# Mixture-of-experts block: 28 products a tile, the sum over F as a column of W2, and a new order on ScalarE and VectorE

## What was changed

- The high and low halves of the hidden values lie side by side in one buffer, `hl`. One product of 256 columns (high times both) takes the place of two products of 128 and 129 columns for the Gram matrix.
- The four W2 buffers have 130 columns an expert in place of 128, with ones in the last two of the high part. The sum over F comes as column 129 of the product with W2.
- TensorE runs `up` of tile p+2 ahead of `down_lo` of tile p.
- ScalarE: the clip at zero is an operation of its own place in the order (`clipped`); `sum_` of tile p stands between it and the first root of tile p-1. The other operations are reordered, and `scaled` runs one step later.
- VectorE: the second statistics (`bstats2`) run one step later, behind the reciprocal, and ahead of the affine step.
- W1's last rows are loaded into other rooms in the setup.

```diff
-        rl = [kq[:, n * F // 2:(n + 1) * F // 2].bitcast(F16).rearrange("p (c n) -> p c n", c=FC) for n in range(2)]
-        w1h, w1l, w2h, w2l = ([sb(f"{name}_{c}", [P, E * P], F16) for c in range(FC)]
+        WS = P + 2
+        w1h, w1l, w2h, w2l = ([sb(f"{name}_{c}", [P, E * WS], F16) for c in range(FC)]
-        rh = [sb(f"rh{n}", [P, 2 + FC * CH], F16) for n in range(3)]
+        hl = [kq[:, n * F:(n + 1) * F].bitcast(F16) for n in range(2)] + [sb("hl2", [P, 2 * F], F16)[:, :]]
+        hl = [t.rearrange("p (c n t) -> p c n t", c=FC, n=2) for t in hl]
...
+            for c in range(FC):
+                eng.memset(w2h[c][:, :].rearrange("p (e f) -> p e f", f=WS)[:, :, P:], 1.0)
...
                 for c in range(FC):
-                    wh, wl = (chunk(t, j, c) for t in (w2h, w2l))
-                    mm_beside(ps[:, 0:D], rh_own(j, c), wh, c == 0)
-                    mm_beside(ps[:, 0:D], rh_own(j, c), wl)
-                    mm_beside(ps[:, D:D + P + 1], rh_own(j, c), rh_then_one(j, c))
+                    mm_beside(ps[:, 0:D + 1], hl[j % 3][:, c, 0, :], chunk(w2h, j, c, P + 1), c == 0)
+                    mm_beside(ps[:, 0:D], hl[j % 3][:, c, 0, :], chunk(w2l, j, c))
...
                 for c in range(FC):
-                    wh = chunk(w2h, j, c)
-                    mm_beside(ps[:, 0:D], rl[j % 2][:, c, :], wh)
-                    t = mm_beside(ps[:, D + P:D + 2 * P + 1], rl[j % 2][:, c, :], one_then_rh(j, c))
+                    hi, lo = (hl[j % 3][:, c, n, :] for n in range(2))
+                    mm_beside(ps[:, D + 1:D + 1 + 2 * P], hi, hl[j % 3][:, c, :, :])
+                    t = mm_beside(ps[:, 0:D + 1], lo, chunk(w2h, j, c, P + 1))
                 t.then_inc(p_y, 1)
...
                 down_hi(p)
                 if p + 2 < SLOT_TILES:
                     addresses(p + 2)
-                down_lo(p)
                 if p + 2 < SLOT_TILES:
                     up(p + 2)
+                down_lo(p)
...
             def sum_(j):
                 eng.wait_ge(p_y, j + 1)
-                eng.activation(square_mask[j % 2][:, P:P + 1], psY[j % 3][:, D + P:D + P + 1], ACT.Copy, scale=-1.0 / F
+                eng.activation(square_mask[j % 2][:, 0:1], psY[j % 3][:, D:D + 1], ACT.Copy, scale=-1.0 / F
                                ).then_inc(s_hsum, 1)
...
                     relu1(p + 1)
-                if 0 <= p - 1 < SLOT_TILES:
-                    sum_(p - 1)
-                if 0 <= p - 3 < SLOT_TILES:
-                    std2(p - 3)
+                if 0 <= p - 5 < SLOT_TILES - 4:
+                    scaled(p - 5)
                 if 0 <= p - 4 < SLOT_TILES:
                     gate_share(p - 4)
                 if 0 <= p - 2 < SLOT_TILES:
                     relu2(p - 2)
-                if 0 <= p - 4 < SLOT_TILES:
+                if 0 <= p - 3 < SLOT_TILES:
+                    std2(p - 3)
+                if 0 <= p - 1 < SLOT_TILES:
+                    clipped(p - 1)
+                if p < SLOT_TILES:
+                    sum_(p)
+                if p - 4 >= SLOT_TILES - 4:
                     scaled(p - 4)
                 if 0 <= p - 1 < SLOT_TILES:
                     std1(p - 1)
...
                     roots(p)
                 if 0 <= p - 3 < SLOT_TILES:
-                    aggr2(p - 3)
+                    bstats2(p - 3)
                 if 0 <= p - 2 < SLOT_TILES:
                     affine(p - 2)
+                if 0 <= p - 3 < SLOT_TILES:
+                    aggr2(p - 3)
                 if 0 <= p - 1 < SLOT_TILES:
                     square_sums(p - 1)
                 if 0 <= p - 3 < SLOT_TILES:
                     gained(p - 3)
-                if 0 <= p - 2 < SLOT_TILES:
-                    bstats2(p - 2)
```

More of the change, by code:

```diff
@@ L136, in build @@
         w2f = sb("w2f", [P, E * FC, D])
-        w1h, w1l, w2h, w2l = ([sb(f"{name}_{c}", [P, E * P], F16) for c in range(FC)]
+        WS = P + 2
+        w1h, w1l, w2h, w2l = ([sb(f"{name}_{c}", [P, E * WS], F16) for c in range(FC)]
                               for name in ("w1h", "w1l", "w2h", "w2l"))
-        w1_last = [t[:, :].bitcast(F32) for t in w2h + w2l]
         w2_mean = sb("w2_mean", [P, E * D])
@@ L149, in build @@
         c2 = sb("c2", [P, E * D])
+        w1_last = [t[:, n * F:(n + 1) * F] for t in (w2_mean, c2) for n in range(E * D // F)] + [
+            t[:, 0:E * P].bitcast(F32) for t in w2l]
         g2 = sb("g2", [P, E * D])
@@ L216, in build @@
         NZ = 5
-        CH = P + 2
         xsT = [kb_room[:, n * P:(n + 1) * P].bitcast(F16).rearrange("p (h t) -> p h t", h=2) for n in range(NX)]
@@ L259, in cols, with by_expert @@
             return t[:, e_ * F:(e_ + 1) * F]
+        def by_expert(t):
+            return t[:, :].rearrange("p (e f) -> p e f", f=WS)[:, :, 0:P]
         def unit(t, n):
-            return t[n % FC][:, n // FC * H * P:(n // FC + 1) * H * P].rearrange("p (e f) -> p e f", e=H)
+            return by_expert(t[n % FC])[:, n // FC * H:(n // FC + 1) * H, :]
         def unit_in(t, n):
@@ L288, in rooted, with hi_all, lo_all @@
             return p - LAG1 + 1
[L290 to L300, removed]
+        def hi_all(j):
+            return hl[j % 3][:, :, 0, :]
+        def lo_all(j):
+            return hl[j % 3][:, :, 1, :]
         SHARE_AT = 16
@@ L608, in gpsimd @@
                 eng.memset(sd[n][:, :], 1.0)
-            for n in range(3):
-                eng.memset(rh[n][:, 0:2], 1.0)
-                eng.memset(rh[n][:, 2:].rearrange("p (c n) -> p c n", c=FC)[:, :, P:], 1.0)
+            for c in range(FC):
+                eng.memset(w2h[c][:, :].rearrange("p (e f) -> p e f", f=WS)[:, :, P:], 1.0)
             eng.iota(iota_e[:, :, :], [[0, GT], [1, E]], base=0, channel_multiplier=0,
@@ L633, in gpsimd @@
             for n in range(2):
-                eng.affine_select(out=square_mask[n][:, 0:P], in_=ones[:, :], compare_op=ALU.is_equal, fill=0.0,
+                eng.affine_select(out=square_mask[n][:, 1:P + 1], in_=ones[:, :], compare_op=ALU.is_equal, fill=0.0,
                                   base=0, pattern=[[-1, P]], channel_multiplier=1)
@@ L1048, in down_lo, with chunk @@
                 for c in range(FC):
-                    wh = chunk(w2h, j, c)
-                    mm_beside(ps[:, 0:D], rl[j % 2][:, c, :], wh)
-                    t = mm_beside(ps[:, D + P:D + 2 * P + 1], rl[j % 2][:, c, :], one_then_rh(j, c))
+                    hi, lo = (hl[j % 3][:, c, n, :] for n in range(2))
+                    mm_beside(ps[:, D + 1:D + 1 + 2 * P], hi, hl[j % 3][:, c, :, :])
+                    t = mm_beside(ps[:, 0:D + 1], lo, chunk(w2h, j, c, P + 1))
                 t.then_inc(p_y, 1)
-            def chunk(t, j, c):
-                return t[c][:, bass.ds(off[j], P)]
+            def chunk(t, j, c, n=P):
+                return t[c][:, bass.ds(off[j], n)]
             def addresses(j):
-                off[j] = column(eng, regs[j // PACK], j)
+                e_ = (regs[j // PACK] >> (BITS * (j % PACK) + P.bit_length() - 1)) & (E - 1)
+                off[j] = eng.snap(e_ * WS, min_val=0, max_val=(E - 1) * WS)
                 for c in range(FC):
@@ L1062, in addresses @@
                         eng.lower_ap(chunk(t, j, c), for_matmul_weights=True)
-                    for t in (w2h, w2l):
-                        eng.lower_ap(chunk(t, j, c))
+                    eng.lower_ap(chunk(w2h, j, c, P + 1))
+                    eng.lower_ap(chunk(w2l, j, c))
             def shares_turned():
@@ L1214, in square_sum @@
             def square_sum(col, src, room, c):
-                eng.activation(room[c][:, :].rearrange("p (e f) -> p e f", e=E), of_chunk(src, c), ACT.Square,
+                eng.activation(by_expert(room[c]), of_chunk(src, c), ACT.Square,
                                accum_out=ss[:, col * FC + c:col * FC + c + 1]).then_inc(s_ss, 1)
@@ L1342, in relu1 @@
                 eng.wait_ge(p_h, j + 1)
-                eng.activation(rh_all(j), psH[j % 3][:, :].rearrange("p (c n) -> p c n", c=FC), ACT.Relu
+                eng.activation(hi_all(j), psH[j % 3][:, :].rearrange("p (c n) -> p c n", c=FC), ACT.Relu
                                ).then_inc(s_rh, 1)
@@ L1347, in sum_, with clipped, std1 @@
                 eng.wait_ge(p_y, j + 1)
-                eng.activation(square_mask[j % 2][:, P:P + 1], psY[j % 3][:, D + P:D + P + 1], ACT.Copy, scale=-1.0 / F
+                eng.activation(square_mask[j % 2][:, 0:1], psY[j % 3][:, D:D + 1], ACT.Copy, scale=-1.0 / F
                                ).then_inc(s_hsum, 1)
-            def std1(j):
+            def clipped(j):
                 eng.wait_ge(s_s2, j + 1)
                 eng.activation(vv[j % 4][:, :], s2[j % 4][:, :], ACT.Relu).then_inc(s_vv, 1)
+            def std1(j):
                 eng.wait_ge(s_vv, j + 1)
@@ L1871, in r_lo @@
                 eng.wait_ge(s_rh, j + 1)
-                eng.scalar_tensor_tensor(out=rl[j % 2][:, :, :], in0=psH[j % 3][:, :].rearrange("p (c n) -> p c n", c=FC),
```

(3 more changed lines are left out.)

## The program it belongs to

```python
xt = x.reshape(-1, D)                                  # D = 128, F = 512, E = 8, K = 2
probs, idx = jax.lax.top_k(softmax(xt @ Wr + br), K)
h = einsum('td,edf->etf', xt, W1) + b1
h = layernorm(relu(h), g1, be1)                        # over F
y = einsum('etf,efd->etd', h, W2) + b2
y = layernorm(relu(y), g2, be2)                        # over D
out = einsum('te,etd->td', gate, y)
```

## Baseline

| | |
|---|---|
| time, median of 3 runs | 319.47 us (317.53 to 323.76) |
| profiled execution: time, span | 321.46 us, 319.8 us |
| granted clock, mean | 0.847 (1.00 from 200 us to 250 us) |
| PE busy | 259.3 us, 81%, 2818 products; PEld 2818 weight loads |
| DVE, ACT, POOL busy | 72%, 66%, 60% |
| slot loop, first to last ReLU of the hidden values | 145.4 us to 297.9 us, 71 tiles |
| instruction queue q8 | 24 packets, 0.39 MB |

### Profiler output for the unedited kernel

How to read it: one execution, slowest core, us unless ns; L and a number is a source line. 1 busy time by engine, 2 the same in 40 slices (tenths; PEclk the granted TensorE clock), 3 DMA queues, 4 the chain that set the end, 5 groups by cost and what they waited for, 6 DMA issues and landing times.

```text
span 319.8 us, 9189 instructions
## 1 busy us (share of the span) xinstructions
PE 259.3 (81%) x2818; PEld 202.7 (63%) x2818; DVE 231.9 (72%) x1091; ACT 211.8 (66%) x795; POOL 190.5 (60%) x300
## 2 busy tenths in 40 slices
PE   2996839996957564749977999988889998899995
PEld 2464636655454432229967887978788987798631
DVE  1778838543088295658966888798799998789975
ACT  2447536727473686726956898797699997789820
POOL 8403636571707273738466776776767776677660
PEclk9979655577657575858979999999999999999998
DMA  6994762211311321335522233223221764541337
GB/s 178 352 286 145 226 202 67 68 58 42 121 32 58 91 75 60 91 70 135 71 65 58 61 78 61 61 60 68 53 69 43 192 137 125 133 119 37 94 129 240
DMA packets 48668, 34.49 MB, mean 108 GB/s; under 512 B 26870, under 2 KB 42742, under 8 KB 48619
## 3 DMA queue, kind: packets, MB, share of 16 engines
q1 hardware_dynamic: 38972, 22.80, 26.3%
q0 software_dynamic: 6592, 9.00, 10.2%
q10 hardware_dynamic: 3056, 2.11, 2.2%
HBM read 15.11 MB, written 12.02 MB: 85 GB/s over the span
## 4 chain that ended last, share of the span: by engine, by line
PE 40%; ACT 18%; DVE 18%; another core or an unknown queue 14%; issue 7%; DMA 1%; DVEq 1%; ACTq 0%
PE bank L723 22%; PE bank L727 16%; DVE kq L1872 3%; ACT rh L1343 2%; DVE w2f L1639 2%; ACT sd L1355 2%; ACT ex L1173 2%; DVE vo L1877 2%; ACT rg L1370 2%; ACT xt L1196 2%; ACT cx L1375 1%; ACT cxT L1360 1%; DMA wr<-in_L_ffn_Wr 1%; ACT w1l L1215 1%
## 5 line engine op out<-in xcount | busy, mean ns | idle before, releaser
L667 POOL DMA_INDIRECT slot_rows<-pay,pos x64 | 65.3, 1021 | 59.6 <-DVE pay L1745 42.6
L723 PE MATMUL bank<-kb_room,w1h 128*128 128x128 f16 x568 | 57.7, 223 | 0.9 <-issue 0.7
L1343 ACT ACTIVATE rh<-bank 128x512 f16<-128x512 f32 x71 | 41.5, 585 | 24.1 <-remote 12.9
L723 PE MATMUL bank<-kb_room,w1l 128*128 128x128 f16 x284 | 53.0, 223 | 0.6 <-issue 0.6
L727 PE MATMUL bank<-w2h,rh 128*128 x284 | 52.3, 221 | 1.3 <-ACT rh L1343 1.0
L727 PE MATMUL bank<-w2l,rh 128*128 x284 | 52.2, 221 | 0.7 <-issue 0.7
L727 PE MATMUL bank<-rh 128*128 128x129 f16 x284 | 52.2, 222 | 0.5 <-issue 0.5
L681 POOL DMA_INDIRECT answers<-vo,words_of x36 | 35.9, 997 | 24.0 <-ACT vo L1375 21.6
L727 PE MATMUL bank<-w2h,kq 128*128 x284 | 40.8, 223 | 10.5 <-DVE kq L1872 5.5
L1872 DVE SCALAR_TENSOR_TENSOR kq<-bank,rh 128x512 f16<-128x512 f32 x71 | 47.9, 675 | 0.4 <-ACT rh L1343 0.4
L723 PEld LDWEIGHTS bank<-kb_room,w1h 128*128 x568 | 44.8, 100 | 1.3 <-issue 1.3
(11 more groups left out here) (259 smaller groups left out, 647.5 us busy)
## 6 DMA issues: line engine op xcount, KB each, us to landing
x_tok<-in_x SPq DMA_DIRECT2D x8, 256.0 KB, 6.6
w1f<-in_L_ffn_W SPq DMA_DIRECT2D x2, 1024.0 KB, 9.4
pay<-pay SPq DMA_DIRECT2D x8, 256.0 KB
w1f<-answers SPq DMA_DIRECT2D x8, 256.0 KB
w2f<-answers SPq DMA_DIRECT2D x8, 256.0 KB, 3.1
kb_room<-slot_rows SPq DMA_TRANSPOSE x71
words_of<-slot_rows POOLq DMA_DIRECT2D x71, 1.0 KB
w2h<-in_L_ffn_W SPq DMA_DIRECT2D x4, 256.0 KB, 8.2
```

Of the source, the lines that this page charges most:

```text
L667: eng.indirect_dma_start(slot_words, bass.IndirectOffsetOnAxis(ap=pos[:, g % 2, k, i:i + 1], axis=0), pay[g % 2][:, k, i, :].bitcast(U32), ...
L723: return eng.matmul(dst, lhsT, rhs, start=start, stop=stop)
L1343: eng.activation(rh_all(j), psH[j % 3][:, :].rearrange("p (c n) -> p c n", c=FC), ACT.Relu).then_inc(s_rh, 1)
```

## Measured

The kernel now needs 2.3% less time.

| | before | changed |
|---|---|---|
| time, median of 10 runs each | 320.46 us (315.79 to 324.88) | 314.68 us (309.15 to 318.27) |
| ratio, 95% interval | | 0.977 (0.968 to 0.986) |
| profiled execution: time, span | 321.46 us, 319.8 us | 316.86 us, 315.2 us |
| loop, first to last low half on VectorE, 70 distances | 153.2 us | 149.3 us |
| distance in an undisturbed tile (median) | 1.86 us | 1.78 us |

The kernel got faster by about 2%, and the interval leaves open whether it is a little more or less; the ratio is taken over the undisturbed runs of both, so it is not the quotient of the medians. Of the 4.6 us between the two spans, about 4 us lie in the loop. The last two rows of the table are worked out from the 71 starts of the low half (`r_lo`) in the VectorE timeline: in these two executions the undisturbed tiles got faster, and the stops cost as much as before.

What follows compares the result with a forecast made beforehand. The prediction took VectorE, without a gap at 1.85 us a tile, and an equally full ScalarE as bounds, TensorE close behind. It summed 2.8 us plus about 3 us of stops, less a little, to near 6 us: 314 us, 308 to 320.

Steps and rivals of the forecast that it cites:

- either term: The two savings summed for the slot-tile loop: 71 x 0.04 = 2.8 us on VectorE, about 3 us of the stops.
- losing the wait for the reciprocal: VectorE, slot-tile loop: the affine step no longer sits out the reciprocal's 0.15 us; 0.04 us a tile, 2.8 us.
- Fewer products mean fewer stops: Slot-tile loop: if stops are instruction fetches, an eighth fewer instructions saves about two at 1.8 us; about 3 us summed.
- The columns stay: TensorE, slot-tile loop: one 256-column product replaces two of 128, so TensorE itself gains hardly 0.02 us a tile.
- The low half comes behind the up products: TensorE, slot-tile loop: with the next tile's up products first, the 5.0 us wait for `kq` should mostly go.
- ScalarE loses 0.1 us between clip and root: ScalarE, slot-tile loop: the wait from clip to root goes, about 0.1 us.
- The strongest way to the other side: Loop: ScalarE's sum delays the previous tile's root, closing a ring; 0.1 us more a tile, 326.5 us; slower 0.07.

## Review

### Why the prediction held, and where it was wrong

The forecast of 314 us met the measured 314.68 us, but not by the terms of its sum: the runs show no sure gain from either term, and the order that brings most of it had no term. That the number met is luck.

**The main cause is TensorE's new order**: the products with W1 (`up`) of tile p+2 now run ahead of the products with the low half of the hidden values of tile p. That order, alone in the kernel before (with a third buffer for the low half, which no operation waits for), gave a ratio of 0.973 (0.965 to 0.981), as much as the whole change (0.977). The products and the column sum alone gave 0.998 (0.992 to 1.004), ScalarE's order alone 1.013 (1.003 to 1.023), and the changed kernel with VectorE's order put back still had 0.979 (0.969 to 0.989). By the medians on the chip of the two decisive runs the order alone took 313.64 us, the products and the column sum alone 318.49 us, the kernel before 322.63 us; so the order is 4.9 us ahead, and a smaller part of the products is not excluded. Nor is TensorE's order the whole gain: with that one order put back the changed kernel still had 0.987 (0.977 to 0.996).

What the order does shows in one stop of the kernel before, a stop being a tile whose low half starts 2.05 us or more behind the one before it. Lines of its timeline, start us, us, engine, line, operation, idle time before and what ended it:

```profile
230.15 0.22 PE L723 MATMUL bank<-kb_room,w1l 128*128 128x128 f16 x1
230.20 0.67 DVE L1872 SCALAR_TENSOR_TENSOR kq<-bank,rh 128x512 f16<-128x512 f32 x1
...
231.87 0.60 ACT L1343 ACTIVATE rh<-bank 128x512 f16<-128x512 f32 x1 [1.27 <-PE bank L723]
232.36 0.17 ACT L1348 ACTIVATE square_mask<-bank 128x1 f32<-128x1 f32 x1
...
232.56 0.43 DVE L1877 CUSTOM_DVE_ANT_0 vo<-bank,square_mask 128x257 f32<-128x257 f32 x1 [1.23 <-ACT square_mask L1348]
...
233.38 0.67 DVE L1872 SCALAR_TENSOR_TENSOR kq<-bank,rh 128x512 f16<-128x512 f32 x1
...
234.11 0.23 PE L727 MATMUL bank<-w2h,kq 128*128 x1 [0.74 <-DVE kq L1872]
...
234.57 0.28 PE L723 MATMUL bank<-kb_room,w1h 128*128 128x128 f16 x2
```

ReLU is late, the sum over F stands behind it, the square sums behind the sum, and the low half behind the square sums. TensorE sits idle for 0.74 us until the low half is there, although its next up products need nothing of it: they start only at 234.57 us. With the new order alone, a stop of the same kind looks like this:

```profile
227.11 0.67 DVE L1872 SCALAR_TENSOR_TENSOR kq<-bank,rh 128x512 f16<-128x512 f32 x1
...
228.74 0.22 PE L723 MATMUL bank<-kb_room,w1h 128*128 128x128 f16 x1 [0.49 <-issue]
...
228.82 0.60 ACT L1343 ACTIVATE rh<-bank 128x512 f16<-128x512 f32 x1 [1.30 <-remote]
...
229.51 0.43 DVE L1877 CUSTOM_DVE_ANT_0 vo<-bank,square_mask 128x257 f32<-128x257 f32 x1 [1.26 <-ACT square_mask L1348]
...
230.31 0.28 PE L723 MATMUL bank<-kb_room,w1h 128*128 128x128 f16 x2
230.33 0.67 DVE L1872 SCALAR_TENSOR_TENSOR kq<-bank,rh 128x512 f16<-128x512 f32 x1
...
231.06 0.23 PE L727 MATMUL bank<-w2h,kq 128*128 x1
```

The stop begins with as long a wait at ReLU, 1.30 us, and VectorE is just as late. But TensorE runs its up products from 230.31 us on, in the very 0.7 us in which VectorE makes the low half, and takes the low half at 231.06 us with no gap. Over the loop, TensorE's wait for the low half fell from 5.0 to 0.6 us; with the products and the column sum alone, in the old order, it was 7.2 us. ReLU's idle time that the profile puts down to the up products fell with it. Its rows from 145 to 298 us (total us, times, longest us), one of the kernel before, one with the order alone, and two with the products and the column sum alone:

```profile
ACT rh L1343 <- PE bank L723: 10.4, 13, 1.7
...
ACT rh L1343 <- PE bank L723: 3.0, 5, 1.8
...
ACT kq L1339 <- PE bank L720: 9.5, 10, 1.6
...
ACT hl L1339 <- PE bank L720: 3.2, 3, 1.4
```

How these shorter waits become time is argued and not shown. In the two stops above the low half starts 3.18 us and 3.22 us behind the one before it, so this pair shows a wait that goes and no time that it saves. In the one execution profiled of each, the stops fell from 21, holding 23.4 us above the median of 1.86 us, to 16 with 16.8 us: fewer stops, of about the same length. But the products and the column sum alone had 17 with 18.0 us, and TensorE's wait was no shorter there.

That the engine does not let later products overtake a waiting one is what the Trainium skill's page "PSUM — Partial Sum Buffer" states in its section "Engine vs sequencer instructions": products start and complete in program order. The 0.74 us gap ahead of products that were free to run agrees.

Point by point:

- *VectorE sets an undisturbed tile at 1.85 us, and losing the wait for the reciprocal saves 0.04 us a tile, 2.8 us in all.* The tile did get shorter, and the size was too small: it went from 1.86 to 1.78 us, and back to 1.86 us with VectorE's order put back. Only 0.03 us of it lie at the wait itself (the operation behind the aggregation starts 0.09 us after it, before it was 0.12 us); other operations follow one another a little faster too. That it brings time was wrong as far as the runs can tell: with the order put back the ratio was 0.979, not nearer to 1. In the faster tile TensorE and VectorE both run without a gap, and its stops cost 24.4 us above the median, where the slower tile's cost 17.5 us in the one execution profiled of each. This is the first step of the sum that failed.
- *Fewer products mean fewer stops, about 3 us.* Not borne out, the second step that failed. The instruction queue q8 moved 21 packets in place of 24, and the stops kept 24.4 us against 23.4 us. With the wide product split in two, 24 packets were back, the stops took 22.9 us, and the ratio was 0.981 (0.970 to 0.991). The products and the column sum alone had 21 packets and stops of 18.0 us, at a ratio of 0.998; by the medians of 318.49 us against 322.63 us, a few us from fewer products are not excluded. The Trainium skill's page "Runtime: NRT & Kernel Launch" (section "Instruction fetch mechanics") says that instructions come in blocks of 16 KiB and that the cost of crossing one is mostly hidden; 0.39 MB in 24 packets agrees with the size, and the cost of a block shows in no run here.
- *The columns stay, so TensorE itself gains hardly anything.* Right: 28 products take 1.79 us, as much as 32 at 0.056 us each, and with the wide product split in two an undisturbed tile still took 1.79 us.
- *The low half comes behind the up products, so 5.0 us of TensorE's wait should mostly go.* Right (0.2 us left), and the order that does it is the main cause; but the prediction gave it no term in its sum. In the changed kernel a wait of 9.1 us for the affine step took its place.
- *ScalarE loses 0.1 us between clip and root.* About right in an undisturbed tile: the root still starts 0.22 us behind the clip, but the sum over F, which had 0.08 us of its own, now fits in between. It brings no time: ScalarE's new order alone gave 1.013. It is needed all the same beside VectorE's new order: with ScalarE's order put back nearly every tile from 190 us on took 2.15 us, in a ring of reciprocal, statistics, affine step, aggregation, second root, scaling, clip and first root.
- *The strongest way to the other side: a ring through root, reciprocal and affine step, 0.1 us more a tile.* It did not come in undisturbed tiles. In stops it did: TensorE waited 9.1 us for the affine step. This wait goes with ScalarE's new order: with VectorE's order put back alone 5.4 us of it were left, with TensorE's order put back 0.6 us, and with ScalarE's order put back none.

What stays open: what starts a stop. In the stop of the kernel before, the row names TensorE's up products as what ReLU waited for, but the last of these ahead of it started at 230.15 us and took 0.22 us, ScalarE stood idle from 230.60 us on, and the next up products were still running when ReLU started. In the stop with the new order alone TensorE itself halts, 0.49 us amid its up products with no wait named, and ReLU starts 0.08 us after it goes on, released by what the profile calls remote. No run isolated the cause. It is also open where the gain comes from that is left with TensorE's order old (0.987, 0.977 to 0.996): from the orders of ScalarE and VectorE together, or from the products. VectorE's order was not tried alone.

### What to carry to other kernels

Where an engine runs its program in order, put work that is ready ahead of work that waits for another engine, even if the undisturbed tile shows no wait there: here it was worth 2.7% (ratio 0.973) at an unchanged tile of 1.86 us. A shorter undisturbed tile need not shorten the kernel if its stops cost more, as 24.4 us at 1.78 us a tile against 17.5 us at 1.86 us did here, in one execution of each; so look at the distribution of the tile times, not at the most frequent one. And where a change has several parts, run each alone as well as each put back: putting back one of two orders that belong together measures the mismatch. Give a step that the trace shows, as the 5.0 us of wait here, a term in the sum, or say why it has none.

### What the runs showed of the hardware

The same VectorE operation took a different time by what stood ahead of it. The square sums took 421 ns behind the affine step and 391 ns behind the aggregation; the affine step 351 ns behind the aggregation and 331 ns behind the statistics. With VectorE's order put back both read 0.42 and 0.35 us again. A product of 256 columns took as much time on TensorE as two of 128, 0.11 us from start to start against 0.056 us.
